# Norm scale and shift on VectorE, and GpSimd's subtractions tied to moments of VectorE's pair of heads

### What is the reference?

```python
x = einsum('btki,oik->bto', xb, conv_w) + conv_b + xb.mean(axis=2)
h = (x - mu) * rsqrt(var + EPS) * ln_gamma + ln_beta      # token norm: the scale and shift of the change
h = h + attn(layernorm(h), W_qkv, W_out)                  # softmax over 16 heads
h = h + moe(layernorm(h), router_w, w1, b1, w2, b2)       # expert of the largest logit
```

### What was edited?

GpSimd's `scale_shift` is gone. VectorE now computes, in pair 3, (u - mean) * gamma and then times rstd plus beta, each as one `scalar_tensor_tensor` a tile: six instructions in place of three. GpSimd's subtraction of chunk k waits, besides for its high half, for a point of pair p = k // 2 + 1: with k even for the first of the pair's `mask_max` instructions to be done, with k odd for `divide` of the pair's first head. The order of the rest of GpSimd's work around the subtractions is set to that.

```diff
-        def scale_shift(engine, bb):
-            engine.wait_ge(normed, nth(bb, 2, 0))
-            engine.tensor_tensor(z[:, :, :], z[:, :, :],
-                                 gam[0:TP, :].unsqueeze(1).to_broadcast([TP, NT, D]), ALU.mult).then_inc(affine, 1)
...
                 for k in ks if 0 in rels else ():
                     pool.wait_ge(chunk_hi_made, b * N_CHUNKS + (k + 1))
+                    stand_alone(pool)
+                    p = k // 2 + 1
+                    if k % 2 == 0:
+                        pool.wait_ge(masked, nth(b, NT * H, NT * 2 * p))
+                    else:
+                        pool.wait_ge(probs_ready, nth(b, H, 2 * p))
...
-                split(b, (0, 1, 2), rels)
+                split(b, (0, 1), rels)
...
-                split(b, (3, 4), rels)
+                split(b, (2, 3), rels)
...
-                split(b, (5, 6), rels)
-                if 1 in rels and not first:
-                    scale_shift(pool, b + 1)
-                split(b, (7, 8), rels)
+                split(b, (4, 5), rels)
+                split(b, (6, 7), rels)
...
-                split(b, (9, 10, 11), rels)
+                split(b, (8, 9, 10, 11), rels)
...
+            def affine_norm(bb):
+                for t in range(NT):
+                    last = V.scalar_tensor_tensor(out=z[:, t, :], in0=u[:, t, :], scalar=mv[:, 0, t, 0:1],
+                                                  in1=gam[0:TP, :], op0=ALU.subtract, op1=ALU.mult)
+                last.then_inc(normed, 1)
+                ve.wait_ge(normed, nth(bb, 2, 0))
+                ve.wait_ge(rstd_made, nth(bb, 2, 0))
+                for t in range(NT):
+                    last = V.scalar_tensor_tensor(out=h1[:, bass.ds((bb % 2) * (NT * D) + t * D, D)], in0=z[:, t, :],
+                                                  scalar=rstd[:, 0, t:t + 1], in1=bet[0:TP, :],
+                                                  op0=ALU.mult, op1=ALU.add)
+                last.then_inc(affine, 1)
...
                     if p == 3 and 1 in rels:
-                        ve.wait_ge(rstd_made, nth(b + 1, 2, 0))
-                        normalise(z, lambda t: u[:, t, :], 0).then_inc(normed, 1)
-                        if 0 not in rels:
-                            scale_shift(ve, b + 1)
+                        affine_norm(b + 1)
...
-                        ve.wait_ge(affine, nth(b + 1, 2, 1))
+                        ve.wait_ge(affine, nth(b + 1, 1, 0))
```

More of the change, by code:

```diff
@@ L932, in emit @@
                     if p == 4 and 1 in rels:
-                        ve.wait_ge(affine, nth(b + 1, 2, 1))
+                        ve.wait_ge(affine, nth(b + 1, 1, 0))
+                        stand_alone(ve)
                         for t in range(NT):
```

### What did one profiled run look like?

How to read it: one execution, slowest core, us unless ns; L and a number is a source line. 1 busy time by engine, 2 the same in 40 slices (tenths; PEclk the granted TensorE clock), 3 DMA queues, 4 the chain that set the end, 5 groups by cost and what they waited for, 6 DMA issues and landing times. The chain is left out here.

```text
span 1023.0 us, 23599 instructions
## 1 busy us (share of the span) xinstructions
PE 935.0 (91%) x6482; PEld 790.1 (77%) x6483; DVE 727.2 (71%) x2340; ACT 506.6 (50%) x1497; POOL 255.0 (25%) x228
## 2 busy tenths in 40 slices
PE   4698999999999999999999999972999999999996
PEld 2577887787787787878788778751888888888885
DVE  4678688778678778868768877755566666666674
ACT  3557657647657556756665766720222222222221
POOL 3436134224124224124223422211010110110111
PEclk9899999999999999999999999995999999999998
DMA  7147546235245344443533524457856478882110
GB/s 276 63 148 247 164 124 216 61 125 203 71 128 174 107 143 129 153 124 123 184 93 123 185 84 134 155 201 303 328 196 254 171 288 319 327 300 78 41 34 6
DMA packets 73786, 168.33 MB, mean 165 GB/s; under 512 B 11435, under 2 KB 33714, under 8 KB 70648
## 3 DMA queue, kind: packets, MB, share of 16 engines
q1 hardware_dynamic: 56448, 146.15, 41.0%
q0 software_dynamic: 8064, 13.26, 4.3%
q10 hardware_dynamic: 9208, 8.21, 2.8%
HBM read 104.00 MB, written 64.55 MB: 165 GB/s over the span
## 5 line engine op out<-in xcount | busy, mean ns | idle before, releaser
L630 ACT ACTIVATE probs<-probs,nmax 125x125 f32<-125x125 f32 (+2 forms) x384 | 188.4, 495 | 17.9 <-DVE nmax L861 16.4
L521 POOL TENSOR_TENSOR raw<-raw,raw_hi 128x512 fp32r<-128x512 f32 x96 | 125.1, 1305 | 259.3 <-ACT raw_hi L586 259.1
L872 DVE TENSOR_SCALAR probs<-probs,rinv 125x125 f32<-125x125 f32 (+2 forms) x384 | 151.4, 451 | 7.5 <-issue 3.0
L686 ACT ACTIVATE sg<-gs 128x512 f32<-128x512 f32 x62 | 39.2, 632 | 198.9 <-DVE gs L1080 198.9
L586 ACT ACTIVATE aT_hi<-pv 128x375 fp32r<-128x375 f32 x64 | 31.1, 485 | 182.9 <-PE pv L1272 182.9
L1124 PE MATMUL aux<-nT_hi,wq_hi 128*128 128x376 f32 x256 | 96.1, 375 | 5.6 <-ACT n2T L586 3.8
L573 POOL DMA_INDIRECT out_rows<-yo,ids x31 | 30.3, 976 | 283.2 <-DVE yo L1099 274.4
L1272 PE MATMUL pv<-probsT,vv 125*64 125x375 f32 (+2 forms) x768 | 96.5, 385 | 0.7 <-DVE probsT L877 0.7
L1124 PE MATMUL aux<-ew,actT_hi 128*128 x496 | 95.7, 291 | 0.4 <-DVE ys L1092 0.4
L1272 PEld LDWEIGHTS pv<-probsT,vv 125*64 125x64 f32 x768 | 50.0, 137 | 52.7 <-issue 42.8
L1124 PE MATMUL aux<-nT_hi,wq_lo 128*128 128x376 f32 x256 | 86.2, 337 | 0.0
(11 more groups left out here) (214 smaller groups left out, 2611.5 us busy)
## 6 DMA issues: line engine op xcount, KB each, us to landing
raw<-in_w SPq DMA_DIRECT2D x96, 256.0 KB, 3.6
expert_w_hi<-raw_hi SPq DMA_DIRECT2D x96, 256.0 KB, 2.0
expert_w_lo<-raw SPq DMA_DIRECT2D x96, 256.0 KB, 2.4
ew<-expert_w_hi SPq DMA_DIRECT2D x8, 3072.0 KB
ew<-expert_w_lo SPq DMA_DIRECT2D x8, 3072.0 KB
ew<-in_b SPq DMA_DIRECT2D x8, 1024.0 KB
xT_in<-in_xT SPq DMA_DIRECT2D x8, 750.0 KB, 4.9
hs<-token_rows ACTq DMA_DIRECT2D x31, 130.0 KB
```

Source lines behind the costliest of these rows:

```text
L521: pool.tensor_tensor(raw[:, i, :].bitcast(F32R), raw[:, i, :], raw_hi[:, i, :].bitcast(F32), ALU.subtract).then_inc(chunk_lo_made, 1)
L630: last = nc.scalar.activation(s, s, ACT.Exp, bias=nmax[:, h % 4, t:t + 1], scale=-1.0, accum_out=rsum[:, h % 4, t:t + 1])
L686: nc.scalar.activation(sg[:, j, :], gs[:, j, :], ACT.Sigmoid).then_inc(gated, 1)
L872: last = V.tensor_scalar(s, s, rinv[:, h % 4, t:t + 1], None, ALU.mult)
```

### How long did it take before?

| what | value |
|---|---|
| median of 3 executions | 1028.33 us (1024.11 to 1029.22) |
| profiled execution, its time / its span | 1024.78 / 1023.0 us |
| busy of the span: PE, DVE, ACT, POOL | 935.0, 727.2, 506.6, 255.0 us |
| stretch 330 to 400 us (about one batch): PE, DVE, ACT, POOL | 67.81, 53.34, 43.04, 18.73 us |
| stretch 48 to 600 us, idle PE by the same view | 27.76 us |
| normalising one tile of the token norm on VectorE (L818, z<-u) | 407 ns |
| GpSimd's multiplication (L344) and addition (L348) | 1859 and 1843 ns |

### What was expected?

TensorE was taken to bound the first phase. VectorE would be freed 5 less 2 less 1.2 us a batch, 14 to 16 in the phase, of which TensorE could use 5: forecast 1023 us, between 1015 and 1031.

### Did it help?

Slower: a run takes 1.5% more time than it did.

The changed kernel takes 1040.26 us (median of 4, 1037.89 to 1043.07) beside 1026.22 us of the kernel before in the same series: 1.0147 times as long, 95% interval 1.0123 to 1.0172. It is slower by about 14 us, outside the forecast range. The profiled execution took 1040.93 us, its span is 1038.8 us.

What follows compares the result with a forecast made beforehand.

Steps and rivals of the forecast that it cites:

- TensorE bounds the first phase: First phase: TensorE is busy 67.81 of 70 us around one batch, VectorE 53.34, which counts only where TensorE waits.
- the divisions lose time to GpSimd's passes: VectorE's 128 divisions: about 0.31 us of each looks like waiting for GpSimd, 40 us in all or 5 a batch.
- The sum of freed VectorE time: VectorE, first phase: 5 less 2 less 1.2, some 2 us a batch freed, 14 to 16 us in the phase.
- a third of TensorE's 15.3 us of waits: TensorE's waits for copied transposed probabilities and masked scores, 60 to 600 us: a third, 5 us, would be gained.
- the collisions in pairs 3 and 5: An odd subtraction starts just when VectorE goes on to the norms and should still cost about 1 us each.
- The added instructions: VectorE gets three more instructions a batch, about 0.4 us each, 1.2 us.
- The way to the other side: Pair 3's six instructions collide, delaying pair 4's masking; TensorE waits about 1 us more in seven batches, 1035 us; slower 0.12.
- the later subtractions have room for their stores and loads: The later stores of the weight halves have more than a pair of slack before their buffers are needed.

Runs made afterwards that it cites:

- VectorE's part alone: The kernel before with scale and shift moved to VectorE as six instructions in pair 3, GpSimd subtracting without the new waits; 1040.05 us, ratio 1.0147.

### Why was the prediction wrong?

The main cause of the slowdown: VectorE works through its instructions in order, and in pair 3 the six norm instructions stand ahead of its copy of the second head's transposed probabilities, which TensorE's next scores wait for. The copy came 2.73 us later than before where 1.07 us could be lost. TensorE waited 1.74 us there, and the pair took 11.44 us in place of 9.63 in six batches and 11.27 in a seventh: 12.5 of the 16.3 us that the first phase of the profiled run lost. With the norm moved behind that copy and nothing else altered, the kernel took 1027.84 us beside 1024.09 of the kernel before, and the pair 9.63.

- That TensorE bounds the first phase, and that VectorE's time counts only where TensorE waits for it, held: VectorE became 15.6 us less busy and the kernel 14 us slower.
- That the divisions lose time to GpSimd's passes held, in size too: forecast were 40 us of such waiting, and 35.7 went (151.4 to 115.7 us). But the mean of 1.18 us a division hid where the waiting stood: in batch 3, three of sixteen divisions took 2.93, 3.52 and 1.77 us, those of the second heads of pairs 0, 3 and 5, and the others 0.87.
- The sum of freed VectorE time, 14 to 16 us, was met by the 15.6 us measured, with some luck: the divisions gave less than forecast, and two groups that the sum did not hold gave 4.5 and 1.9 us (the equality test on the logits, 6.0 to 1.5 us, and the normalising of the output rows, 10.3 to 8.4). The step that failed is the next one, that a third of TensorE's 15.3 us of waits, 9.3 for ScalarE's copies of transposed probabilities and 6.0 for masked scores, would end sooner. Hardly any did: 15.0 us are left of them. The time was freed in divisions that stand behind the last copy of their pair, where TensorE was not waiting. The costs, about 1 us of collision in each of pairs 3 and 5 and 1.2 us of added instructions a batch, were set off against that gain as if a microsecond of VectorE were worth the same everywhere; they fell ahead of the copy.
- The terms themselves: the collisions in pairs 3 and 5 were forecast at about 1 us each and measured at 1.03 (2.30 less 1.27) and 0.96 (2.01 less 1.05). The Trainium skill, "SBUF — State Buffer", section "Who interferes with whom", says that a VectorE instruction with two SBUF inputs contends with a GpSimd instruction that reads SBUF, and that the port pair the two share is an exclusive lock. Pair 3 agrees: the three instructions with u and gamma took 1.27 us alone and 2.30 beside a subtraction. The added instructions were forecast at 1.2 us and came to 1.70, since the six, 1.27 us and 1.28 us with a wait of 0.20 us between, take 2.67 us up to the copy where the three took 0.97. With the collision removed and the instructions left in place, TensorE's wait fell from 1.74 to 0.70 us and the pair to 10.40: of its 1.81 us, 1.04 are the collision and 0.77 the added instructions. In pair 5 the collision made TensorE wait 0.39 us, and the pair took 9.65 us in place of 9.20; with the subtraction held until behind the copy it took 9.20 again. That loss, about 3.3 us in all, used up what pair 6 gained: 9.49 to 9.55 us in batches 1 to 6 of the four kernels with the new waits, 10.05 to 10.06 in the two without. Which wait of GpSimd gives that gain was not tried.
- The way to the other side that the prediction named, a collision in pair 3 that delays TensorE about 1 us in each of seven batches, 1035 us, had the place right. The link was not the masking of pair 4 but the copy ahead of it, and the delay was 1.74 us.
- That the later subtractions have room for their stores and loads held: ScalarE waited 1.6 us in all for chunks, and with the new waits in place and only the norm moved behind the copy, pairs 1 to 4 of batches 1 to 7 took as long as in the kernel before. The new waits alone, with scale and shift left on GpSimd, still cost 0.95%: three normalising instructions stretched to 2.02 us push back the second division, which beside GpSimd takes as long as before (3.58 us, 3.52 before), and the masking of the next pair comes 1 us later. VectorE's part alone cost as much as the whole change (1.0147), because another subtraction then met the second three instructions (2.31 us).

What stays open: pair 0 of batches 2 and 3 lost 1.8 us each to a stall of VectorE of 2.65 and 2.68 us. It shows in all four kernels with the six instructions (2.65 to 2.94 us) and not in the two that keep three (1.3 to 1.5 us, at another instruction). It is the size of the 0.3% that the kernel with the norm behind the copy, and the one with the two subtractions held back, still lost. That it comes with the changed instruction stream is read from these traces; its cause was not tried. Pair 3 of the last batch, which has no norm, lost 1.57 us at a granted clock of 0.50, and did so in the trace of the changed kernel alone.

### What carries over to other kernels?

Before moving work to an engine that runs in order, look up which instruction behind the new place another engine waits for, and how much it has to spare: here 1.07 us decided, not the 16 us that the engine gained. Put added work behind the last result that the bounding engine needs. When a start time is tied to "just after" an instruction, see what the other engine does next: the subtraction released by a division met the two norms that follow it.

### What did the runs show of the hardware?

- The three-operand instruction of VectorE with two SBUF inputs and 256 columns takes about 480 ns, and 1512 to 1518 beside a GpSimd subtraction in the changed kernel; three of them lose about 1.03 us to one subtraction of 1.28 to 1.46 us. The instruction with one tensor and two values a row is stretched as well: three normalising instructions of pair 5 took 1.05 us alone and 2.01 beside a subtraction.
- In the four kernels with the six norm instructions, a gap of 2.65 to 2.94 us between two masking instructions of VectorE in pair 0 of batches 2 and 3 alone; in batches 4 to 6 it is 0.3 to 0.6 us.
- The granted clock fell to 0.50, 1.2 of 2.4 GHz, for about 3 us in the last batch of the first phase, over 1 us after TensorE had ended a wait of 2.10 us; before the change TensorE waited as long at the same place and the clock stayed at 1.00.
